# Rotary embedding of the first attention layer: one of the two half products with the sines moves from VectorE to GpSimd

**Profile.** The page is one execution under the profiler, slowest core; times in us unless marked ns, Lnnn a source line. Parts: engine busy times, 40 slices in busy tenths (PEclk is TensorE's granted clock), DMA queues, the critical chain, the costliest instruction groups (busy, mean ns, idle before and its releaser), DMA issues.

```text
span 2171.1 us, 42557 instructions
## 1 busy us (share of the span) xinstructions
PE 1852.4 (85%) x12142; PEld 1478.9 (68%) x12142; DVE 1619.4 (75%) x3742; ACT 1301.9 (60%) x3721; POOL 1139.8 (53%) x1115
## 2 busy tenths in 40 slices
PE   4899989989999379999999999999950999999980
PEld 3676667667666256767767777777640999999980
DVE  6878888887886687877878777878641677777756
ACT  3655655655565357777777777777711666666750
POOL 4423333433331167776776776777207555655645
PEclk8999999999999789999999999999965999999995
DMA  5100100110010100000011000000005555555523
GB/s 199 40 25 24 48 24 24 36 37 24 24 48 11 39 15 26 26 26 25 25 31 43 25 25 25 25 26 25 11 1 203 182 195 192 193 192 198 202 82 112
DMA packets 83734, 148.27 MB, mean 68 GB/s; under 512 B 4640, under 2 KB 60448, under 8 KB 83232
## 3 DMA queue, kind: packets, MB, share of 16 engines
q1 hardware_dynamic: 80544, 138.71, 18.5%
q0 software_dynamic: 3072, 8.39, 1.2%
HBM read 128.74 MB, written 18.35 MB: 68 GB/s over the span
## 4 chain that ended last, share of the span: by engine, by line
PE 47%; issue 20%; DVE 10%; POOL 10%; ACT 8%; DMA 4%; ACTq 0%; POOLq 0%; SPq 0%; DVEq 0%
PE bank L709 6%; PE bank L684 5%; PE bank L694 5%; PE bank L804 4%; PE bank L806 4%; PE bank L805 4%; DMA w_qkv<-wa_in_dram 3%; POOL w_lo L552 3%; POOL times_cos L505 3%; ACT probs L925 2%; PE bank L653 2%; PE bank L654 2%; PE bank L655 2%; PE bank L723 2%; PE bank L725 2%
## 5 line engine op out<-in xcount | busy, mean ns | idle before, releaser
L925 ACT ACTIVATE probs<-bank,negmax 128x128 f32<-128x128 f32 (+3 forms) x768 | 412.9, 538 | 233.2 <-DVE negmax L1133 221.7
L1145 DVE TENSOR_SCALAR probs<-probs,rinv 128x128 f32<-128x128 f32 (+3 forms) x768 | 490.4, 639 | 0.1
L936 ACT ACTIVATE probsT<-bank 128x128 f32<-128x128 f32 (+3 forms) x768 | 342.9, 447 | 220.8 <-PE bank L694 206.3
L1133 DVE TENSOR_REDUCE negmax<-bank 128x1 f32<-128x128 f32 (+3 forms) x768 | 364.3, 475 | 141.6 <-PE bank L686 139.5
L694 PE MATMUL bank<-identity,probs 128*128 128x128 f32 x1920 | 342.7, 277 | 43.0 <-ACT probsT L936 32.9
L505 POOL TENSOR_TENSOR times_cos<-projected,cosT 128x512 f32<-128x512 f32 x80 | 113.1, 1414 | 338.3 <-ACT projected L908 338.2
L694 PEld LDWEIGHTS bank<-identity,probs 128*128 128x128 f32 x1920 | 207.4, 141 | 100.3 <-issue 46.8
L552 POOL TENSOR_TENSOR w_lo<-w_qkv,w_hi 128x256 fp32r<-128x256 f32 x200 | 167.0, 835 | 102.4 <-ACT w_hi L883 84.9
L520 POOL TENSOR_TENSOR q_hl<-projected,ones 64x512 fp32r<-64x512 f32 x126 | 135.5, 1076 | 159.8 <-ACT projected L910 150.6
L804 PE MATMUL bank<-slot_hi,w_hi 128*128 128x256 f32 x736 | 210.9, 287 | 2.0 <-DVE slot_lo L1328 2.0
L805 PE MATMUL bank<-slot_lo,w_hi 128*128 128x256 f32 x736 | 209.2, 284 | 0.0
(11 more groups left out here) (166 smaller groups left out, 4966.3 us busy)
## 6 DMA issues: line engine op xcount, KB each, us to landing
w_even<-w_in_dram SPq DMA_DIRECT2D x36, 1024.0 KB, 7.1
w_odd<-w_in_dram SPq DMA_DIRECT2D x33, 1024.0 KB, 7.0
w_qkv<-wa_in_dram SPq DMA_DIRECT2D x17, 768.0 KB, 4.3
w_qkv<-wb_in_dram SPq DMA_DIRECT2D x17, 768.0 KB, 4.3
w_o<-oa_in_dram SPq DMA_DIRECT2D x16, 512.0 KB, 3.5
w_o<-ob_in_dram SPq DMA_DIRECT2D x16, 512.0 KB, 3.6
slot_tok<-slot_rows SPq DMA_DIRECT2D x23, 256.0 KB, 9.5
slot_results<-result SPq DMA_DIRECT2D x23, 256.0 KB, 2.2
```

What stands on the lines that cost most here:

```text
L925: act.activation(probs[:, i, 0:w], score_bank[u % N_SCORE][:, 0:w], ACT.Exp, bias=negmax[:, i:i + 1], accum_out=rowsum[:, i:i + 1])\
L936: act.activation(probsT[:, j % 2, i, 0:q + 1, q * P:(q + 1) * P], turn_bank[u % N_TURN][:, 0:(q + 1) * P].rearrange("p (k n) -> p k n", n= ...
L1133: dve.tensor_reduce(negmax[:, i:i + 1], score_bank[u % N_SCORE][:, 0:(Q_ORDER[u % QT] + 1) * P], AX_X, ALU.max, negate=True).then_inc(c["m ...
L1145: dve.tensor_scalar(probs[:, i, 0:w], probs[:, i, 0:w], rinv[:, i:i + 1], None, ALU.mult)\
```

**Timings so far.**

| what | before |
|---|---|
| time, median of 3 runs | 2177.22 us (2170.84 to 2177.76) |
| time of the profiled execution | 2172.82 us, span 2171.1 us |
| TensorE, weight load | busy 1852.4 us, 1478.9 us |
| VectorE | busy 1619.4 us |
| ScalarE | busy 1301.9 us |
| GpSimd | busy 1139.8 us |
| rotations: first start and last start of a half product | 33.1 and 676.6 us |
| one half product with the sines, least, median, most | 686, 1099, 1741 ns (first), 684, 1134, 1695 ns (second) |
| product with the cosines, least, median, most | 1265, 1291, 1804 ns |
| VectorE idle until the product with the cosines | 1.2 us, once |

**Task.**

```python
def _rope(t):
    ...
    t1, t2 = jnp.split(t, 2, axis=-1)
    rot = jnp.concatenate([-t2, t1], axis=-1)
    return t * cos + rot * sin
...
q = h @ q_project.T + q_bias
k = h @ k_project.T + k_bias
...
q = _rope(q)
k = _rope(k)
scores = jnp.einsum('bgrqd,bgkd->bgrqk', qg, k) * scale
attn = jax.nn.softmax(scores + mask, axis=-1)
out = jnp.einsum('bgrqk,bgkd->bgrqd', attn, v)
...
return out @ o_project.T
```

**Patch.** In the first attention, GpSimd makes the product with the sines that goes to the upper 64 partitions, raises its semaphore, waits for it, and then makes the product with the cosines as before, and waits for that as well. VectorE makes only the other half product, and waits for twice the count of GpSimd's semaphore ahead of the sum. Nothing else is changed.

```diff
                     pool.wait_ge(c["x_bank_empty"], x_number + 1)
                     if ph.first:
+                        pool.tensor_tensor(times_sin[D1 // 2:D1, i, :], projected[0:D1 // 2, i, :],
+                                           sinT[0:D1 // 2, :], ALU.mult).then_inc(c["cos_ready"], 1)
+                        pool.wait_ge(c["cos_ready"], 2 * number + 1)
                         pool.tensor_tensor(times_cos[:, i, :], projected[:, i, :], cosT[:, :], ALU.mult)\
                             .then_inc(c["cos_ready"], 1)
+                        pool.wait_ge(c["cos_ready"], 2 * number + 2)
                         return
...
                     dve.tensor_tensor(times_sin[0:D1 // 2, i, :], projected[D1 // 2:D1, i, :],
-                                      sinT[D1 // 2:D1, :], ALU.mult)
-                    dve.tensor_tensor(times_sin[D1 // 2:D1, i, :], projected[0:D1 // 2, i, :],
-                                      sinT[0:D1 // 2, :], ALU.mult).then_inc(c["sin_ready"], 1)
+                                      sinT[D1 // 2:D1, :], ALU.mult).then_inc(c["sin_ready"], 1)
                     dve.wait_ge(c["sin_ready"], number + 1)
-                    dve.wait_ge(c["cos_ready"], number + 1)
+                    dve.wait_ge(c["cos_ready"], 2 * (number + 1))
```

**Forecast.** TensorE was taken to set the pace, waiting on VectorE's queue ahead of the output products. A later sum, 16 times 0.3 or about 5 us with some lost in slack, led to 2181 us, range 2170 to 2194.

**Effect.** Change in run time: +0.58%.

| what | before | after |
|---|---|---|
| time, median | 2171.45 us (2170.14 to 2177.76, 5 runs) | 2184.99 us (2182.48 to 2189.05, 5 runs) |
| after over before, 95% interval | | 1.0058 (1.0043 to 1.0072) |
| profiled execution, its span | 2172.82 us, 2171.1 us | 2182.48 us, 2180.4 us |
| VectorE busy, GpSimd busy | 1619.4 us, 1139.8 us | 1571.4 us, 1251.0 us |
| ScalarE's first and last copy into `wo_hi` of this layer | 85.3 and 707.9 us | 88.0 and 716.4 us |

The kernel became slower by 13.5 us. The profiled execution after is the fastest of the five, so the two traces differ by 9.3 us only. The `wo_hi` copy comes once a step, so between the first and the last lie 14 full steps and a shorter one: 2.7 us of the difference lie ahead of the first, 5.8 us between the first and the last (622.6 and 628.4 us), 0.8 us behind.

The account below looks back on a forecast made before the run.

Parts of the forecast that it names:

- VectorE's queue lies on the path to TensorE's output products: First attention: about 2.2 us in each of some 14 steps hang on VectorE's queue, through maxima, exponentials and ScalarE's copy.
- the engines shut each other out: VectorE and GpSimd in the rotation: a half product took 1.13 instead of 0.69 us behind the weight subtraction.
- GpSimd's half product costs like its whole one: GpSimd's added half product estimated at 1.29 us, like its cosine product, both having 512 elements per partition.
- a time within 0.3% of before: Whole kernel: time changed by no more than 0.3% either way, chance 0.52.
- the last sum: VectorE's sum later by 0.3 us in one rotation per step: 16 times 0.3, about 5 us, some lost in slack.
- The strongest way to the other side: Rotation: GpSimd's two products run undivided, VectorE's sum begins 0.5 us earlier, and the time ends at 2169 us.

**Why the time rose, and where the forecast was right and wrong.**

**The main cause.** GpSimd's added half product takes as much time from VectorE as VectorE saves, and more. The two engines shut each other out while they work on SBUF. GpSimd's product lasts 1.28 us where VectorE's lasted 0.69. Taking the half product from VectorE and giving it to nobody brought the kernel to 2111.98 us, 62 us below the kernel before; a GpSimd product of the same shape on constant tables, which VectorE doesn't wait for, with GpSimd's own waits as in the change, brought it back to 2177.55 us. The product in its real place made 2184.99 us with the new wait of GpSimd behind the product with the cosines, and 2210.45 us without that wait. So relief (62 us) and GpSimd's product (98 us without the wait, 2210.45 less 2111.98) are both large, the wait gives back 25 us, and the 13.5 us are what is left (98 less 62 less 25 is 11, by construction, since the terms are differences between the same kernels; the kernel before stood at 2171.45 to 2173.69 us in the sets of runs that give them).

VectorE's own time shows the same order. Its products and sum of one rotation, with its idle time ahead of them, come to an estimated 3.2 us (mean of some 71 rotations, summed from the groups of instructions in the traces) before the change, 1.9 with the half product left out, 3.3 with the product on tables, 3.4 after the change and 3.8 without the wait; the kernels took 2172, 2112, 2178, 2185 and 2210 us.

The Trainium skill, "SBUF — State Buffer", sections "Who interferes with whom" and "Summary: rules for kernel authors", says that a VectorE instruction with two SBUF inputs contends with a GpSimd instruction that reads SBUF, that the one which issues first holds the shared ports to its end, and that the other is fully blocked. By that rule, the traces agree: VectorE's sum took 1.80 us where GpSimd's product on tables had started 0.01 us earlier, and ended 0.55 us behind that product; where the sum started first it took 0.69 us.

**What was right.** The forecast was 2181 us, in a range of 2170 to 2194, with a slower kernel likelier than a faster one. Three of its readings hold: VectorE's queue lies on the path to TensorE's output products (wait 2.37 us before, 2.76 after), the engines shut each other out, which it read from one half product of 1.13 instead of 0.69 us, and GpSimd's half product costs like its whole one (1.29 us forecast, 1.26 to 1.30 seen undisturbed).

**What was luck.** The forecast started from 2177.22 us, the median of three runs of the kernel before; five runs gave 2171.45. So it put the rise at about 4 us and the rise was 13.5, and part of the nearness of 2181 to 2184.99 comes from the higher start. What it held likeliest, a time within 0.3% of before (0.52), did not come; the kernel is 0.58% slower, to which it gave 0.33.

**The step that was mis-sized** is the last sum, "I take 0.3 us, for one rotation per step ... about 5 us, of which some is lost in slack". The rotation of each step's first query head did become 0.38 us longer. But three things were missing around it:

- The clock. A step with a stretch of TensorE at its lower level takes 1.5 us more (43.12 against 41.61 us). There were 5 such steps of 14 before and 7 after; in the change without GpSimd's new wait all 14. This is 3.0 of the 5.8 us that the middle steps lost in the traces.
- The first step. 2.7 us were lost ahead of the first `wo_hi` copy.
- The other rotations. The forecast counted one of five per step, and of TensorE's waits only the one ahead of the output products, about 2.2 us a step. With the half product left out a step became 3.3 us shorter, and only 1.45 of that was this wait (2.37 to 0.92); over the kernel that is 0.77 us for each of the 80 rotations (62 by 80). A net of 0.3 us was the small difference of two terms of 0.8 to 1.2 us per rotation.

**The new wait was not counted at all.** The forecast says nothing of GpSimd's wait behind its product with the cosines. It leaves 0.16 us in which VectorE's sum gets in ahead of the weight subtraction: in one rotation of the first head the sum took 0.69 us with the wait and 1.19 without, in the median of all query heads 0.94 and 1.13, and the kernel without it 2210.45 us. Put alone into the kernel before, it costs 8 us (2180.59 against 2172.12).

**The strongest way to the other side** that the forecast named, that GpSimd's two products run undivided and the sum begins 0.5 us earlier, did not come about. They did run almost undivided (1.30 and 1.31 us) in the rotation of the second head, but then VectorE's remaining half product was the one held up, for 1.82 us, and the sum began 3.43 us after GpSimd's start instead of 3.27 before the change.

**Open.** With the wait in place the parts do not add up: changing the first head's rotation alone costs 18 us, all others 15, the whole 13.5, and the wait alone 8. Less the wait, 10, 7 and 5 us remain, which still don't add. In the traces the wait for the transposed probabilities is 0.6 to 0.8 us a step in the parts, as before the change, and 0.2 us in the whole, and the lower clock level shows in 9, 8 and 7 of 14 steps; which engine gets in first at each rotation differs, and what sets it stays open.

**What to carry to other kernels.**

Moving half of an elementwise product from VectorE to GpSimd was no relief here, where both work on SBUF in the same microsecond: in such a place price GpSimd's whole duration as time taken from VectorE, and ask whether VectorE's own duration was shorter. Look at who starts first by hundredths of a microsecond at each handover; here a wait that only lets the critical engine in first was worth 25 us beside the change and cost 8 us without it, so it has to be measured where it will stand. And where a change is the difference of two large terms, measure one of them alone (leave the work out) before believing in a small sum.

**What the runs showed of the hardware.**

- GpSimd's product on 64 partitions by 512 took 1262 ns at least and 1281 in the median, on 128 partitions by 512 1263 and 1282; on 64 by 256 it took 729. In these three shapes its time goes by the columns, not by the partitions. The Trainium skill, "GPSIMD Engine Reference", section "Instruction dispatch", says that each of eight cores works on its own 16 partitions of an instruction; these durations fit that.
- Maxima, which read PSUM (0.67 us over 512 columns), and `oT_lo`, with one input in PSUM (0.68 us), kept their time beside GpSimd (673, 674 and 674 ns, and 683, 682 and 685 ns in the mean before, after and with the half product left out); products, sums and the scaling of probabilities, all in SBUF, did not (the scaling over 512 columns took 475, 543 and 658 ns in the mean).
- How many of the 14 full steps hold a stretch at TensorE's lower clock level did not follow the length of its wait ahead of the output products alone: 0 of 14 steps at a wait of 0.9 us, 5 at 2.37, 7 at 2.76, all 14 at 3.27, but 12 at 2.1 us with GpSimd's added product over half the columns.
